# A two-layer vision tower: half of attention 1's first value products behind the scores, the feed-forward's mean products behind the attention outputs

## What was changed

The value products of the first image are split by chunk: chunk 0 stays ahead of the scores, chunk 1 goes behind the scores and the scale columns, and the signal that these values are done goes with it. The scale columns, which shared bank 2 with those values, go to bank 3. The mean products of feed-forward 0 (`nm_f`), which stood ahead of the transposes of the probabilities, go behind the products with the values, in the place of three `keep_warm` products.

```diff
-        value_scale = bank[2][0:KR, E:E + GB]
+        value_scale = bank[3][0:KR, E:E + GB]
...
-            def values(b):
+            def values(b, chunks_=range(EC)):
...
-                for c in range(EC):
+                for c in chunks_:
                     keys = hc2T_rep[:, c, b, :, :].rearrange("p j k -> p (j k)")
                     last = mm(value_rows[b], keys, wv1[:, c, :], start=(c == 0), stop=(c == EC - 1))
                 return last
...
             wait("q1_copied")
             wait("hc2_repeated")
-            values(0).then_inc(ev["v1_done"], 1)
+            values(0, (0,))
             scores(0).then_inc(ev["s1_done"], 1)
             scores(1).then_inc(ev["s1_done"], 1)
...
             last.then_inc(ev["vscale_done"], 1)
             wait("rmask_ready")
+            values(0, (1,)).then_inc(ev["v1_done"], 1)
             values(1).then_inc(ev["v1_done"], 1)
...
                 if g == 0:
-                    add_mean(nm_f, lambda c: xn1T[:, c, :])
                     wait("p1_ready", 1)
...
-            keep_warm(3)
+            add_mean(nm_f, lambda c: xn1T[:, c, :])
```

## What the kernel has to compute

```python
h = _L0_tok_ref(x, ...)                              # patches @ W, class token, positions
h = jnp.concatenate([cls_tok ..., h], axis=1)        # 38 tokens an image, 256 wide
h = h + _L0_attn_ref(_layernorm(h), ...)             # attention 0: differential
h = h + _L0_ffn_ref(_layernorm(h), ...)              # feed-forward 0: one product
h = h + _L1_attn_ref(_layernorm(h), ...)             # attention 1: causal, 16 heads of 16
h = h + _L1_ffn_ref(_layernorm(h), ...)              # feed-forward 1: 4 experts, top 1

def _L1_attn_ref(X, q_proj, k_proj, v_proj, o_proj):
    ...
    scores = jnp.einsum('bhqk,bhsk->bhqs', q, k) * scale
    scores = jnp.where(causal, scores, -jnp.inf)
    attn = jax.nn.softmax(scores, axis=-1)
    attn_out = jnp.einsum('bhqs,bhsk->bhqk', attn, v)
    return jnp.einsum('hdv,bhsv->bsd', o_w, attn_out)
```

## Where the time went without the edit

| | before |
|---|---|
| median of 3 runs (lowest to highest) | 62.9 us (62.51 to 63.42) |
| the profiled execution, its time | 63.14 us |
| its span on the slowest core (all cores) | 61.3 us (59.9 to 61.3) |
| TensorE matmuls, busy | 53.5 us, 87% |
| TensorE weight loads, busy | 47.2 us, 77% |
| VectorE, ScalarE, GpSimd busy | 27.3, 22.7, 12.7 us |
| chain that ended last, by engine | PE 64%, DVE 14%, DMA 12%, ACT 2% |
| granted TensorE clock of the cores | 0.988 to 1.000 |

### One profiled run, no edit

How to read it: one execution, slowest core, us unless ns; L and a number is a source line. 1 busy time by engine, 2 the same in 40 slices (tenths; PEclk the granted TensorE clock), 3 DMA queues, 4 the chain that set the end, 5 groups by cost and what they waited for, 6 DMA issues and landing times.

```text
span 61.3 us, 1251 instructions; the slowest of 8 cores (59.9 to 61.3 us)
## 1 busy us (share of the span) xinstructions
PE 53.5 (87%) x480; PEld 47.2 (77%) x480; DVE 27.3 (45%) x97; ACT 22.7 (37%) x64; POOL 12.7 (21%) x37
## 2 busy tenths in 40 slices
PE   4999359898999799999999999999999999999400
PEld 3786339588896677879868869999999999999300
DVE  1000004949969624156979753689511511000650
ACT  2600000457479453337919233902610110132900
POOL 6920007639408960000004000300000000000000
PEclk9999999999999999999999999999999999999999
DMA  0799999998999999899951000000000000000001
GB/s 0 219 236 220 257 296 320 312 315 298 245 326 305 396 353 337 300 342 332 348 215 49 0 0 0 0 0 11 0 0 0 0 0 0 0 11 0 0 0 54
DMA packets 2550, 9.34 MB, mean 152 GB/s; under 512 B 452, under 2 KB 880, under 8 KB 1776
## 3 DMA queue, kind: packets, MB, share of 16 engines
q1 hardware_dynamic: 2480, 9.19, 48.1%
q10 hardware_dynamic: 64, 0.06, 0.3%
HBM read 9.17 MB, written 0.08 MB: 151 GB/s over the span
## 4 chain that ended last, share of the span: by engine, by line
PE 64%; DVE 14%; DMA 12%; ACT 2%; issue 2%; SPq 1%; DVEq 0%; ACTq 0%
PE psum L612 20%; DMA embed_sb<-in_embed 12%; PE psum L310 8%; PE psum L579 5%; PE psum L301 4%; PE psum L553 3%; PE psum L466 3%; PE psum L319 3%; PE psum L408 2%; DVE prod L838 2%; DVE psum L840 2%; PE psum L326 2%; PE psum L341 2%; PE psum L363 2%; SPq L267 1%
## 5 line engine op out<-in xcount | busy, mean ns | idle before, releaser
L612 PE MATMUL psum<-wide,w_sb 128*128 128x128 f32 (+1 forms) x112 | 14.6, 270 | 0.0
L612 PEld LDWEIGHTS psum<-wide,w_sb 128*128 128x128 f32 x112 | 14.0, 192 | 0.0
L301 PE MATMUL psum<-still 128*128 128x256 bf16 x50 | 8.2, 311 | 0.9 <-POOL still L1045 0.9
L301 PEld LDWEIGHTS psum<-still 128*128 128x128 bf16 x50 | 5.5, 115 | 2.0 <-POOL still L1045 0.9
L579 PE MATMUL psum<-wo_sb,wide 128*76 128x128 f32 x32 | 5.9, 274 | 0.0
L341 PE MATMUL psum<-embed_sb 128*76 128x128 f32 x24 | 3.2, 278 | 1.9 <-DMA embed_sb<-in_embed 1.9
L804 DVE BATCH_NORM_STATS2 stats<-psum 76x6 f32<-76x128 f32 x2 | 0.5, 295 | 8.8 <-PE psum L341 8.8
L341 PEld LDWEIGHTS psum<-embed_sb 128*76 128x76 f32 x24 | 2.6, 147 | 2.3 <-DMA embed_sb<-in_embed 2.3
L758 ACT ACTIVATE wide<-up_b 128x76 f32<-128x76 f32 x6 | 1.5, 264 | 7.0 <-DVE up_b L988 7.0
L988 DVE TENSOR_TENSOR up_b<-psum,b_tok 128x76 f32<-128x76 f32 x5 | 1.2, 238 | 6.4 <-PE psum L612 6.1
L669 ACT ACTIVATE hc0T<-psum 128x76 f32<-128x76 f32 x2 | 0.4, 233 | 9.0 <-PE psum L354 9.0
(11 more groups left out here) (198 smaller groups left out, 101.5 us busy)
## 6 DMA issues: line engine op xcount, KB each, us to landing
w_sb<-in_w SPq DMA_DIRECT2D x4, 1024.0 KB, 18.6
wl_sb<-in_wl SPq DMA_DIRECT2D x1, 1024.0 KB, 10.6
wo_sb<-in_wo SPq DMA_DIRECT2D x1, 1024.0 KB, 14.7
embed_sb<-in_embed SPq DMA_DIRECT2D x3, 332.0 KB, 6.0
wqkv_sb<-in_wqkv SPq DMA_DIRECT2D x3, 256.0 KB, 6.1
w_sb<-in_w SPq DMA_DIRECT2D x1, 640.0 KB, 8.3
const_sb<-in_const SPq DMA_DIRECT2D x1, 217.5 KB, 5.7
out<-y SPq DMA_DIRECT2D x1, 80.0 KB, 1.7
```

Of the source, the lines that this page charges most:

```text
L301: mm(o, still[:, :].to_broadcast([P, P]), still[:, :].to_broadcast([P, WARM]), start=not started, stop=not started, skip_group_check=True)
L612: last = mm(o[:, 0:n], w1_sb[:, f, c * NX + e, :], xm[:, e, c, 0:n], start=(k == 0), stop=(k == NX * EC - 1), skip_group_check=True)
```

## Forecast, written ahead of the run

The prediction took TensorE's chain, tied to VectorE's masked keys and ScalarE's in-order copy and exponentials, as the bound. Scores 0.2 us earlier are not passed on; 62.9 + 0.1 for the exponentials gives 63.0 us, range 62.4 to 63.5.

## Measured

Run time went up by 0.52%.

The changed kernel takes 63.17 us (62.82 to 63.78, 22 runs) beside 62.89 us for the kernel before, measured again beside it (22 runs). The ratio is 1.0052, 95% interval 1.003 to 1.0074: slower by 0.33 us, 0.19 to 0.47 (the two medians, taken over all runs, differ by 0.28).

A forecast was written before the change was run, and what follows sets the result against it.

The forecast's parts named there:

- The path of the loss: ScalarE copies the first image's values before the exponentials; the later value half delays both, and the second half's transposes, about 0.1 us.
- the one term that made the sum: ScalarE's copy of the first image's values and the exponentials queued behind it come about 0.1 us later, giving 63.0 us.
- Scores 0.2 us earlier, and no use of it: TensorE's scores, held by VectorE's masked keys, start about 0.2 us earlier, not 0.43; this gain is not passed on.
- The mean products buy nothing ahead of the transposes and cost 0 to 0.05 us behind the attention outputs: On TensorE, the 0.45 us freed becomes waiting; replacing three filler products in a weight-load idle of 0.35 us costs 0 or 0.05.
- the rival in which TensorE's own work is the bound: TensorE's work as the only bound, with 0.45 us of mean products saved: 62.45 us; no separate chance given.
- The strongest slower way: Second image's values end 0.3 us later, VectorE's masking delays its probability copies, mean products delay first output transpose 0.1: 63.3 us.

## Afterwards

### Why the prediction was right, and which term was too small

The forecast was 63.0 us, 0.1 us slower, in a range of 62.4 to 63.5. Measured were 63.17 us and a loss of 0.33 us (0.19 to 0.47). The path of the loss was right; the one term that made the sum, 0.1 us for ScalarE's later copy and exponentials, was about a quarter of the 0.37 us that it measured. The range is wide beside the effect and would have held no change at all as well, so that the time fell into it says little; it is the traces that bear the path out. The head mask below is VectorE's `rmask`, which the change does not touch; times counted from its start are medians of the 8 cores.

**Main cause.** ScalarE copies the first image's values ahead of the exponentials of the scores, and the change makes it wait for the late half of the value products. Counted from the head mask, the copy starts 0.37 us later (3.06 us instead of 2.69) and the exponentials start 0.38 us later, though their own input is ready earlier: the first subtraction starts at 2.39 us and takes about 0.47, so it is there near 2.86, and the exponential starts at 3.44. That idling for an operation in front is what follows from a sentence of the Trainium skill in "PSUM — Partial Sum Buffer", section "Engine vs sequencer instructions": "ScalarE/VectorE/GpSimdE queues are strict FIFO." The trace agrees with it, by the 0.58 us between 2.86 and 3.44. The transposes of the probabilities follow the exponentials, and everything up to the end follows them; VectorE's last product (`y`, the kernel's output) comes 0.42 us later (29.56 us instead of 29.14), which lies within the 0.19 to 0.47 us of the measured times. The copy also feeds GpSimd's masking of the same values, but by the profile that ends near 4.43 us, 0.64 us before the products with the values start (5.07), so it holds nothing up. Two runs show the cause from both sides. With TensorE's products as changed, but the copy waiting for the early half only (the late half then goes to a place that nobody reads, and is left out of these values), that last product came 0.30 us earlier than in the changed kernel; the ratio to the kernel before was 1.0017 (0.9976 to 1.0058), too wide an interval to tell it from the changed kernel's 1.0052 by itself. With TensorE's products as before, but the signal for the copy one product later, the last product came 0.40 us later than before, ratio 1.0105 (1.0074 to 1.0135).

**Scores 0.2 us earlier, and no use of it: right.** They start 0.16 us earlier, held by the masked keys; the subtraction of the maxima is earlier by as much, and its result waits in front of ScalarE. Even with the copy freed from the late half, the exponentials started only 0.03 us before those of the kernel before (3.03 us beside 3.06).

**"Copy and exponentials about 0.1 us later": right in kind, too small.** It was 0.37. Three pieces were missing, told here in the times of the profile before (0.23 us are taken off those of after, whose head mask starts that much later). First, the prediction let the scores run through and end near 31.35; in the trace their second half waits for the second half of the masked keys (the weight loads idle 0.22 us between the halves), and the scores end at 31.71 - 0.23 = 31.48, 0.13 us later. Second, the late value half takes 0.54 us on the chain; the prediction named 0.43 to 0.48 and put 0.50 into its sum. Third, it set the copy at the very end of the products; the chain has 0.02 + 0.04 + 0.05 = 0.11 us from there to its start. With the 0.1 these make 0.38, and 0.37 was measured.

**The mean products buy nothing ahead of the transposes and cost 0 to 0.05 us behind the attention outputs: right.** With them alone moved, the kernel took 62.71 us beside 62.75, ratio 1.0004 (0.9972 to 1.0036). The weight loads then idle 0.66 us where the mean products had stood. The first output transpose starts 0.20 us later, the second one as before, and the residual sum behind them comes 0.04 us later. So the rival in which TensorE's own work is the bound, 62.45 us, falls.

**The strongest slower way, 63.3 us by VectorE's masking of the second image's values: its first half was seen, but it was not the cause.** The masking comes 0.40 us later, and VectorE's copy of the transposed probabilities behind it 0.37. But the later transposes alone put that copy and the products with the values there: with only the signal late, the masking came as early as before, and those products still started 0.40 us later. Only with the value copy freed does the masking show as the next wait: those products then start 0.23 us later than before, and 0.12 us of the end remain; the mean products account for about 0.04 of them, if they cost there what they cost when moved alone.

### What to carry to other kernels

When work is put off on an engine, follow the signal at its end, not the work: here the same products cost 0.40 us when only their signal came one product later. Look at what the consumer has queued behind the operation that waits; its length in the profile says nothing of what stands behind it. And before work is taken from in front of a wait, read what released that wait before: if it was another engine, the time freed becomes idling, as the 0.45 us of the mean products did.

### What the runs showed of the hardware

The stretch behind the head mask repeats more closely than the time of the whole kernel: over 8 cores the products with the values started 4.69 to 4.70 us behind the mask before and 5.06 to 5.08 after, while the mask itself started anywhere from 28.19 to 29.55 and 28.34 to 29.78 us. With the value products alone split, it started as late as 32.59 us on one core, and the products with the values came 5.08 us behind it there, beside 5.07 to 5.08 on the other seven. A difference of 0.04 us could be read there, where the interval of 10 runs of one kernel spans 0.0064 of the time, 0.4 us.
